# Four graph layers on one core: 1/sum turned instead of the heads' output in layers 2 and 4, and the key/query stack of layer 1 filled in two blocks of twelve transfers

### What is the reference?

```python
# layer 1
scores = einsum('bhqd,bhkd->bhqk', q, k) / sqrt(HD)
scores = where(adj > 0, scores + beta * adj, -9e15)
out = einsum('bhqk,bhkd->bhqd', softmax(scores), v)
# layers 2 and 4 (bias: adj, or adj + adj)
a = einsum('bnhd,bmhd->bhnm', q, k) * SCALE + bias[:, None]
a = where(all(a == 0, axis=-1)[..., None], -inf, a)
a = nan_to_num(softmax(a))
o = einsum('bhnm,bmhd->bnhd', a, v).reshape(B, N, HIDDEN)
out = o @ Wo.T + bo
# every layer
x = layernorm(x + layer(x))
```

### Which lines change?

In layers 2 and 4 the 1/sum of each row and head is written out over the head's 32 columns (`rz_wide`, nodes by features), and this is transposed, once. The product of the transposed 1/sum with `oT` goes back into `rz_wide`, is split by one ScalarE copy and one VectorE subtraction into `onT`, and is projected as before. The steps of this are 3, 5, 6, 7 and 8. The sums, maxima and 1/sum of these layers have their columns in the order query tile, head. In layer 1 the stack of the next graph is filled by twelve transfers of keys once the three key chunks are done, and twelve of queries once all six chunks are done, each of half the size; layers 2 and 4 keep one block of twelve.

```diff
+STACKS = {False: ((KC, ((0, KEY, 0), (1, KEY, 0), (2, KEY, 1))), (2 * KC, ((0, QUERY, 2), (1, QUERY, 3), (2, QUERY, 2)))),
+          True: ((2 * KC, ((0, KQ, slice(0, 3, 2)), (1, KQ, slice(0, 4, 3)), (2, KQ, slice(1, 3)))),)}
...
 # SyncE
-                        wait_apart(sp, proj_free, proj_free.at(g, V_USE))
-                        for j in range(J):
-
-                            for r, (first, step) in enumerate(((0, 2), (0, 3), (1, 1))):
-                                sp.dma_start(L.kq_stack[HD * r:HD * r + HD, nb, j, :, :, :].bitcast(F32),
-                                             L.kq_parts[HD * j:HD * j + HD, first:first + step + 1:step, :, :]
-                                             .bitcast(F32)).then_inc(stacked[j].h, 16)
+                        for done, moves in STACKS[L.proj]:
+                            wait_apart(sp, proj_free, proj_free.at(g, done))
+                            for j in range(J):
+
+                                for r, kq, part in moves:
+                                    sp.dma_start(L.kq_stack[HD * r:HD * r + HD, nb, j, kq, :, :].bitcast(F32),
+                                                 L.kq_parts[HD * j:HD * j + HD, part, :, :].bitcast(F32)
+                                                 ).then_inc(stacked[j].h, 16)
...
 # TensorE, layers 2 and 4
-                        if prev and L.proj and s == ONT:
-                            pe.wait_ge(att_free.h, att_free.at(graph(i, b - 1), QT))
-                            for q in range(QT):
-                                ps = end_bank(L, b - 1, QT + q)
...
-                                for c in range(KC):
-                                    mm = t_.transpose(ps[:, P * c:P * c + P], L.o[:, q, P * c:P * c + P], ident[:])
-                                mm.then_inc(att_full.h, 1)
+                        if prev and L.proj and s == TURN:
+                            pe.wait_ge(rz_step.h, rz_step.at(graph(i, b - 1), 3))
...
+                            for gr in range(GROUPS):
...
+                                for q in range(QT):
+                                    mm = t_.transpose(ps[:, N * (gr % 2) + P * q:N * (gr % 2) + P * q + P],
+                                                      L.rz_wide[:, q, P * gr:P * gr + P], ident[:])
...
 # ScalarE
-                        if prev and L.proj and s == ONT + 1:
-                            for q in range(QT):
-                                u = QT + q
-                                act.wait_ge(att_full.h, att_full.at(graph(i, b - 1), u + 1))
-                                a_.activation(L.onT[:, q, 0, :, :].rearrange("p c n -> p (c n)"),
-                                              end_bank(L, b - 1, u)[:, 0:D], ACT.Copy
-                                              ).then_inc(att_hi.h, 1)
+                        if prev and L.proj and s == HI:
+                            act.wait_ge(scaled.h, scaled.at(graph(i, b - 1), 1))
+                            a_.activation(L.onT[:, 0, :, :].rearrange("p c n -> p (c n)"),
+                                          L.rz_wide[:].rearrange("p q d -> p (q d)"), ACT.Copy
+                                          ).then_inc(scaled_hi.h, 1)
...
 # VectorE
-                        if prev and s == NAT + 1:
+                        if prev and L.proj and s == WEIGH:
...
+                            v_.scalar_tensor_tensor(
+                                out=L.rz_wide[:].rearrange("p q (h d) -> p (q h) d", h=H),
+                                in0=L.absmax[:, pb, :, :].broadcast_to([P, QT * H, HD]), scalar=0.0,
+                                in1=L.rz[:, pb, :, :].broadcast_to([P, QT * H, HD]), op0=ALU.is_gt, op1=ALU.mult
+                            ).then_inc(rz_step.h, 1)
+                        if prev and not L.proj and s == NAT + 1:
...
+                        if prev and L.proj and s == SCALE:
...
+                            v_.tensor_tensor(wide[:, 0:2 * N], end_bank(L, b - 1, 0)[:], turned[:, 0:2 * N], ALU.mult
+                                             ).then_inc(att_free.h, 1)
+                            ins = v_.tensor_tensor(wide[:, 2 * N:], end_bank(L, b - 1, 1)[:, 0:N], turned[:, 2 * N:],
+                                                   ALU.mult)
...
+                        if prev and L.proj and s == LO:
+                            dve.wait_ge(scaled_hi.h, scaled_hi.at(gp, 1))
+                            low(L.onT[:, 1, :, :].rearrange("p c n -> p (c n)"),
+                                L.rz_wide[:].rearrange("p q d -> p (q d)"),
+                                L.onT[:, 0, :, :].rearrange("p c n -> p (c n)")).then_inc(scaled_split.h, 1)
```

More of the change, by code:

```diff
@@ L50 @@
 LAG_T, LAG_PV = 2, 4
-NAT, ONT = 4, 8
+NAT = 4
+WEIGH, TURN, SCALE, HI, LO = 3, 5, 6, 7, 8
 OUT, SUM, ESTIMATED, APPLY = 0, 1, 4, 7
@@ L73 @@
 TURNS = len(TURNED_CHUNKS)
-HEADS_USE = {False: (3, 4, 5), True: (5, 8, 11)}
-END_USE = {False: (6, 7), True: (12, 13, 15, 16, 18, 19)}
-ATT_USES = {False: 5, True: 9}
+KQ, KEY, QUERY = slice(0, 2), 0, 1
+STACKS = {False: ((KC, ((0, KEY, 0), (1, KEY, 0), (2, KEY, 1))), (2 * KC, ((0, QUERY, 2), (1, QUERY, 3), (2, QUERY, 2)))),
+          True: ((2 * KC, ((0, KQ, slice(0, 3, 2)), (1, KQ, slice(0, 4, 3)), (2, KQ, slice(1, 3)))),)}
+HEADS_USE = {False: (3, 4, 5), True: (5, 6, 3)}
+END_USE = {False: (6, 7), True: (0, 1, 0, 1)}
+ATT_USES = {False: 5, True: 7}
 class Sem:
@@ L143, in __init__ @@
         if self.proj:
-            self.steps = 3 + BEGUN
+            self.steps = BEGUN
         elif self.attn:
@@ L164, in alloc @@
             self.edge = sb(n + "edge", [P, T, N])
-            self.negmax, self.total = sb(n + "negmax", [P, NH, QT]), sb(n + "total", [P, NH, QT])
-            self.rz = sb(n + "rz", [P, NH, QT])
+            rows = [P, GP, QT * H, 1] if self.proj else [P, NH, QT]
+            self.negmax, self.total, self.rz = sb(n + "negmax", rows), sb(n + "total", rows), sb(n + "rz", rows)
             self.probs = sb(n + "probs", [P, NPB, QT, N])
@@ L176, in alloc @@
             self.oT = sb(n + "oT", [P, GROUPS, N])
-            self.o = sb(n + "o", [P, QT, D])
             if self.proj:
-                self.absmax = sb(n + "absmax", [P, NH, QT])
+                self.rz_wide = sb(n + "rz_wide", [P, QT, D])
+                self.onT = sb(n + "onT", [P, 2, GROUPS, N], F32R)
+                self.absmax = sb(n + "absmax", rows)
                 self.fold = sb(n + "fold", [P, QT, N // 2])
                 self.folded = sb(n + "folded", [P, FOLDS, QT, FOLDED])
-                self.onT = sb(n + "onT", [P, QT, 2, KC, P], F32R)
                 self.o_bias = sb(n + "o_bias", [P, D])
             else:
+                self.o = sb(n + "o", [P, QT, D])
                 self.neg_beta = sb(n + "neg_beta", [P, 1])
@@ L198, in alloc, with row_of @@
             self.c = sb(n + "c", [P, QT, D])
+    def row_of(self, tile, n, h, q):
+        if self.proj:
+            return tile[:, n % GP, H * q + h, :]
+        return tile[:, H * (n % GP) + h, q:q + 1]
     def bias_loads(self, w):
@@ L359, in build @@
         oT_ready = sem("oT_ready")
-        att_hi = sem("att_hi")
+        rz_step = sem("rz_step")
+        scaled = sem("scaled")
+        scaled_hi = sem("scaled_hi")
+        scaled_split = sem("scaled_split")
         att_free = sem("att_free", 2)
@@ L405, in enter @@
                 for s in stacked:
-                    s.per = 16 * 3
+                    s.per = 16 * 3 * len(STACKS[L.proj])
                 x_full.per = x_hi.per = x_split.per = TURNS
@@ L411, in enter @@
                 oT_ready.per = GROUPS
-                att_free.per = (3 if L.proj else 1) * QT
+                att_free.per = (2 if L.proj else 1) * QT
                 att_full.per = att_free.per
                 heads_full.per = GROUPS
-                att_hi.per = QT if L.proj else 0
+                rz_step.per = 3 if L.proj else 0
+                scaled.per = scaled_hi.per = scaled_split.per = 1 if L.proj else 0
                 sc_full.per = sc_read.per = exp_done.per = ptp_full.per = H
@@ L623, in keep_residual @@
                     if L.proj:
-                        pool.wait_ge(att_free.h, att_free.at(graph(i, n - 2), 3 * QT))
+                        pool.wait_ge(att_free.h, att_free.at(graph(i, n - 2), 2 * QT))
                     else:
@@ L794, in scores @@
                     if c == 0:
-                        pe.wait_ge(stacked[j].h, stacked[j].at(g, 16 * 3))
+                        pe.wait_ge(stacked[j].h, stacked[j].at(g, 16 * 3 * len(STACKS[L.proj])))
                     pe.wait_ge(sc_read.h, sc_read.at(g, h + 1 - 2))
@@ L845, in half @@
                             elif gr == GROUPS - 1:
+                                pe.wait_ge(oT_ready.h, oT_ready.at(g, 1))
                                 if is_graph(i, n - 1):
-                                    pe.wait_ge(att_free.h, att_free.at(graph(i, n - 1), 2 * QT + 1))
```

(82 more changed lines are left out.)

### What did one profiled run look like?

One profiled execution on the slowest core, in us unless ns is written; L12 is line 12 of the kernel. 1 busy time (PEld: TensorE's weight loads), 2 busy tenths in 40 slices (PEclk: granted clock), 3 DMA queues, 4 the chain that ended last, 5 costly groups with the idle time before them and its releaser, 6 DMA issues. The chain is left out here.

```text
span 3720.9 us, 100897 instructions
## 1 busy us (share of the span) xinstructions
PE 3535.7 (95%) x27136; PEld 3170.1 (85%) x27136; DVE 2906.2 (78%) x10168; ACT 2393.7 (64%) x7736; POOL 1903.5 (51%) x2700
## 2 busy tenths in 40 slices
PE   7999999979999999996999999999996999999998
PEld 6888888868999999995888888888985899999997
DVE  5888888886777777775788888888885777777777
ACT  5878787876888888884223232322323888888887
POOL 2222222225666666663444454445543666666665
PEclk9999999999999999998999999999998999999999
DMA  5556655555555555544010110111002555555553
GB/s 152 134 133 143 140 138 134 137 132 131 129 128 130 126 132 125 133 117 115 19 39 30 34 34 24 34 35 34 27 26 68 129 127 129 129 128 130 126 133 94
DMA packets 193937, 375.97 MB, mean 101 GB/s; under 512 B 25521, under 2 KB 132273, under 8 KB 193713
## 3 DMA queue, kind: packets, MB, share of 16 engines
q1 hardware_dynamic: 193712, 373.79, 41.3%
HBM read 96.87 MB, written 50.33 MB: 40 GB/s over the span
## 5 line engine op out<-in xcount | busy, mean ns | idle before, releaser
L1230 DVE CUSTOM_DVE_ANT_0 L_shifted<-scores,L_edge 128x256 f32<-128x256 f32 x2304 | 872.8, 420 | 425.4 <-PE scores L799 301.3
L1038 ACT ACTIVATE L_probs<-L_shifted,L_negmax 128x256 f32<-128x256 f32 x2304 | 1151.3, 508 | 48.7 <-DVE L_negmax L1230 48.3
L671 POOL TENSOR_TENSOR L_fold<-L_shifted 128x256 f32<-128x256 f32 x768 | 573.8, 747 | 457.7 <-DVE L_negmax L1230 423.3
L822 PE MATMUL probsT<-ident,L_probs 128*128 128x128 f32 x4608 | 697.1, 273 | 7.7 <-ACT L_pT L1053 3.5
L702 POOL TENSOR_TENSOR L_hp<-L_hp,L_rows 128x384 f32<-128x384 f32 x384 | 408.5, 1071 | 438.3 <-ACT L_hp L1089 437.5
L1053 ACT ACTIVATE L_pT<-probsT 128x512 f32<-128x512 f32 x960 | 569.0, 593 | 67.6 <-PE probsT L822 67.6
L822 PEld LDWEIGHTS probsT<-ident,L_probs 128*128 128x128 f32 x4608 | 534.4, 141 | 17.1 <-issue 9.2
L799 PE MATMUL scores<-L_kq_stack 96*128 96x256 f32 x2304 | 503.3, 300 | 11.0 <-DVE L_negmax L1230 6.1
L734 PE MATMUL proj<-L_w_hi,L_xT_odd 128*128 128x384 f32 x1728 | 490.3, 349 | 1.0 <-ACT L_hp L1089 0.8
L734 PE MATMUL proj<-L_w_hi,L_xT 128*128 128x384 f32 x1728 | 487.8, 348 | 0.6 <-DVE L_v L1202 0.4
L1089 ACT ACTIVATE L_hp<-proj 128x384 f32<-128x384 f32 x384 | 188.7, 492 | 457.4 <-PE proj L734 457.3
(11 more groups left out here) (114 smaller groups left out, 7241.7 us busy)
## 6 DMA issues: line engine op xcount, KB each, us to landing
L_kq_stack<-L_kq_parts SPq DMA_DIRECT2D x1152, 192.0 KB, 4.0
x_after<-y SPq DMA_DIRECT2D x96, 384.0 KB, 4.2
x_tiles<-x_after SPq DMA_DIRECT2D x96, 384.0 KB, 3.2
adj_tiles<-adj SPq DMA_DIRECT2D x128, 256.0 KB, 3.4
x_tiles<-x SPq DMA_DIRECT2D x32, 384.0 KB, 3.2
out<-y SPq DMA_DIRECT2D x32, 384.0 KB, 4.2
stage<-L_gnn_Wk SPq DMA_DIRECT2D x3, 576.0 KB, 8.5
stage<-L_gnn_Wq SPq DMA_DIRECT2D x3, 576.0 KB, 6.6
```

The costliest lines, as they stand in the source:

```text
L671: g_.tensor_tensor(L.fold[:], L.shifted[:, h % NSH, :, 0:N // 2], L.shifted[:, h % NSH, :, N // 2:N], ALU.add).then_inc(fold_half.h, 1)
L822: mm = t_.transpose(pt_ps[h % 2][:, N * kt + P * q:N * kt + P * q + P], L.probs[:, h % NPB, q, P * kt:P * kt + P], ident[:])
L1038: ins = a_.activation(L.probs[:, s % NPB, q, :], L.shifted[:, s % NSH, q, :], ACT.Exp, scale=-1.0, bias=L.negmax[:, H * b + s, q:q + 1], a ...
L1230: ins = v_.tensor_tensor_reduce(L.shifted[:, h % NSH, q, :], sc_ps[h % 2][:, N * q:N * q + N], L.edge[:, QT * (n % GP) + q, :], 1.0, FMAX, ...
```

### How long did it take before?

| | us |
|---|---|
| median of 3 runs (lowest, highest) | 3725.17 (3723.41, 3725.26) |
| profiled execution: its time / its span | 3722.65 / 3720.9 |
| PE, DVE, ACT, POOL busy, whole span | 3535.7, 2906.2, 2393.7, 1903.5 |
| 0 to 930 (layer 1, mostly): PE, DVE, ACT, POOL busy | 834.20, 720.33, 710.67, 273.98 |
| 930 to 1790 (layer 2, mostly): PE, DVE, ACT, POOL busy | 821.45, 641.11, 663.88, 538.72 |
| 2810 to 3721 (layer 4, mostly): PE, DVE, ACT, POOL busy | 870.49, 686.51, 717.82, 587.74 |

### What happened to the run time?

Change in run time: -1.7%.

The changed kernel takes 3663.2 us (3658.32 to 3664.51 in 4 runs) against 3724.29 us for the kernel before (3722.80 to 3725.26 in 4 runs): a ratio of 0.9833, with a 95% interval of 0.9819 to 0.9846. That is 61 us less. The profiled execution's span went from 3720.9 to 3662.8 us.

What follows compares the result with a forecast made beforehand. The prediction took TensorE to bound all four layers, busy 821 of 860 us in the second. From 3725 us it took 48 us for layers 2 and 4 and 25 us for layer 1: 3652 us, range 3630 to 3688 us.

Steps and rivals of the forecast that it cites:

- The two terms of the sum: Savings subtracted from 3725 us: 48 us for layers 2 and 4, 25 us for layer 1.
- 25 us were counted for layer 1: Layer 1: stack's block ends 1 to 5 us earlier against a TensorE wait of 0.94 us per graph.
- 48 us for layers 2 and 4: Layers 2 and 4: 53 us of transposes removed, less about 5 us for a late scores eviction.
- the mechanism: Layer 1: next graph's first key chunk waits for the stack's last landing; ScalarE stood 79.5 us, TensorE saw 26.2 us.
- the 16.3 us for ScalarE's last copy of the heads' output: TensorE's wait behind L1059 in layer 1; some of it may go too, but it was not counted.
- 0.45 to 0.6 us of the queue: Layer 1: estimated queue time of a half transfer, against 0.85 us for a whole one.
- the 1 to 5 us by which this end was to come earlier: Layer 1: query block was to end at 528 to 532 us instead of 533.
- The danger named: Layer 1: half transfers cost 0.85 us, 5 us more in 32 graphs, about 3837 us; chance of slower overall 0.06.
- Nearly all should come off the end: Layers 2 and 4: 53 us of transposes lie in TensorE's own stream, which hardly waits there, so nearly all is saved.
- 5 us of that were set aside: Layers 2 and 4: a late scores eviction may give back about 5 us of the 53 us.
- neither is the limit: Layers 2 and 4: VectorE's 768-wide product and ScalarE's one wide copy for two do not bound the kernel.

### Why the prediction came out right in the total and wrong in its terms

The prediction was 3652 us, 3630 to 3688, with a chance of 0.91 for faster; the kernel took 3663.2 us, faster by 61 us. Total and direction were right. The two terms of the sum were not: 25 us were counted for layer 1, which gave about 48, and 48 us for layers 2 and 4, which gave about 13. That the errors nearly cancel is luck: they have nothing in common.

**The main cause is the stack's early start in layer 1.** With the two blocks of twelve transfers alone, the kernel took 3674.0 us beside 3723.0 us for the one before: 49 us of the 61. The prediction had the mechanism: ScalarE may not write the next graph's first key chunk before the last transfer of the old stack has landed, and TensorE waits for the bank that this chunk holds. The size was off since it counted only that wait, 26.2 us in the stretch read, and set aside the 16.3 us for ScalarE's last copy of the heads' output. That was the same delay seen a second time: ScalarE, held up for 2.7 us at the key chunk, came late to its next jobs. Both went, 0.98 and 0.70 us of a half of 24.64 us. Some 1.7 us in 28 halves, as many as had the longer wait in the stretch read, make 47 us.

**A half transfer cost a little more than estimated; the head start went into the queue, and the gain came with the landing.** 0.45 to 0.6 us of the queue was written, 0.63 us from issue to issue was measured. The stack's block began 5.1 us earlier and took 5.0 us longer. So the queue was done with the 24 half transfers 15.4 us after the load ahead of them, and with the 12 whole ones before 15.5 us after it (one half of each kernel): the 1 to 5 us by which this end was to come earlier did not come. What came earlier, by some 1.8 us, was the last landing, since a half transfer lands 2.2 us after its issue and a whole one 4.0 us; the prediction had no such term. The danger named, that a half transfer costs as much on the queue as a whole one, did not come, but it was near. With all 24 half transfers issued only when the queries were done, the kernel took 3851 us: the split alone makes the queue's block longer, 15.1 us instead of 10.2, and the keys' head start has to pay for it. In that run TensorE waited 4 us in each half of layer 1, and its granted clock fell to half behind the wait, which made a half 2.1 us longer still.

**"Nearly all should come off the end" was the step that failed in layers 2 and 4.** This was said of the six transposes that the change takes out of each graph. With the turned 1/sum alone the kernel took 3709.5 us, 13 us less, where six transposes at 0.83 us in 64 graphs had been counted as 53 us, and 5 us of that were set aside. The traces put the 40 us between 53 and 13 in four places:

- The price was too high. 0.83 us is busy time, with an end that overlaps the next block; from start to start the six took 0.66 us. 64 times 0.17 us is 11 us.
- The 0.95 us subtraction for the scaled output stood ahead of the next input's low part, and TensorE waited 0.17 us in about 60 halves: 10 us.
- In layer 2 VectorE returns 4 us late from the end of each loop turn, before the change and after it. In those 13 halves TensorE now waited for the widened 1/sum and then for a key chunk's low part. The half stayed at 26.9 us, so some 0.5 us times 13, 6 us, did not come.
- Each layer's last graph runs alone through passes that are one behind the other, TensorE idles and the granted clock falls to half: 4 us more at the end of layer 2 and 6 us at the end of layer 4.

These make 37 us of the 40.

**The common reason in the middle two is that VectorE had no slack where the new passes were put.** Of VectorE and ScalarE the prediction said that "neither is the limit"; VectorE was busy for 75% of layer 2. It counted one 768-wide pass more for VectorE and two 384-wide ones less, as many columns as before. There are 768 more: the widened 1/sum and the product are a pass each, and the passes at a graph's end went from 2.2 to 3.0 us. A second pass of 0.96 us for the widened 1/sum made every ordinary half about 1.0 us longer and the kernel 3715 us: it is paid in full. The same pass one step earlier cost 24 us more, since it then stood ahead of the low part that frees a projection's bank. With the subtraction one step later its 0.17 us wait went as expected, but ordinary halves became only 0.1 us shorter and late ones 0.13 us longer, and the kernel took 3662.1 us, no different within the noise.

What stays open is why VectorE's return costs 4 us in layer 2 and nothing in layer 4; code is loaded at the one and not at the other (the last part has the rows), but no run was made for the reason.

### What carries over to other kernels?

Where an engine works in order, one late semaphore shows up as several waits on other engines; add up all that end with that engine before pricing its removal. Price a block of pipelined matmuls by the starts around it, not by its busy time. An engine at 80% can be without slack at the very step where work is added: look at what follows it there in program order, and at a loop's last turn, where nothing hides a longer chain.

### What did the runs show of the hardware?

**A transfer's price on the queue does not go by its bytes alone.** A stack transfer of 192 KB took 0.89 us of the queue at the median and landed 4.0 us after its issue; one of 96 KB took 0.59 us and landed after 2.2 us. Halving the bytes left two thirds of the queue's time. A load of 384 KB (`x_tiles`) took 0.39 us.

**A loop's return can stall one engine while it loads code, and where the code lies seems to decide it.** VectorE idled some 4 us at each turn of layer 2's loop, 46.5 us in 11 waits of 600 us of the changed kernel, with no releaser, and not at all in a stretch of 400 us of layer 4, whose code is the same. In layer 3 it idled in the same way; its row of the waits there, 1750 to 2700 us, and then the instruction queue's packets (and MB, and share of 16 engines) in 950 to 1550 us, layer 2, and 1870 to 2700 us, layer 3:

```profile
DVE L_c L1351 <- issue: 63.7, 13, 5.3
...
q14 instruction: 57, 0.47, 0.2%
...
q14 instruction: 62, 0.51, 0.2%
```

In 2950 to 3550 us, layer 4, that queue moved nothing. Two of its packets fall into the idle time that ends at 1020.7 us, and as many into the one that ends at 1073.5 us. In the kernel that made the widened 1/sum twice, with one pass and its wait more in the loops of layers 2 and 4, the waits in layer 3 were gone, and so were the packets (none in 1890 to 2730 us); layer 3, itself untouched, took 1011.4 us instead of 1021.1. So the stall goes with the loading of code; that the place of the code decides which loop loads is argued from this one run.

The Trainium skill, "Runtime: NRT & Kernel Launch", section "Instruction fetch mechanics", says that a taken branch to code outside the current window makes the engine fetch that code by DMA before it goes on. The packets in the 4 to 5 us at the loops' ends, and their going together when the code moved, agree with it.

**VectorE's wide passes have a plain price.** 768 f32 elements from SBUF took 953 to 958 ns, whether the operands were full tiles or broadcast over each head's 32 columns. The Trainium skill, "VectorE: DVE Perf Modes", section "The TRN2 errata", gives (N+151)/0.96 ns for an f32 addition of two tensors, which makes an estimate of 957 ns for N = 768; the trace agrees with its 953 to 958 ns.

**TensorE's clock fell within a short drain, and behind a repeated wait.** At the end of layer 4 it was idle 1.92 us, busy under 1 us and idle 3.15 us again, and the next projection ran at half the granted clock, 1.2 of 2.4 GHz, with 0.69 us for its first matmul instead of 0.44. In the kernel before it was idle for 0.50, 0.89 and 1.31 us around the same work, and the granted clock stayed at 1.00. With all half transfers issued late it waited 4 us in each half of layer 1 and the granted clock was 0.91 on the mean of 250 to 890 us; with waits of about 1 us, in the kernel before, it was 1.00.
